# A two-layer expert and delta-rule kernel: column sums, lists sorted on TensorE, f32 weight gathers and accumulated results

## The edit

Attention A sums the normalized tokens by columns on PE (one matmul column per 128 features, accumulated over the tiles) and multiplies the sum by the two weight matrices as vectors. No weight table is written: each 1024x2048 expert matrix is gathered from f32 in two pieces straight into BF16 buffers, and expert 0 is loaded ahead of each expert stage. Instead of scattering the tokens, the kernel sorts the list: one-hot matrices built by DVE are multiplied on PE, and give for each sorted place its token, its result row and its probability. Turns gather their tokens by that list. Layer 2 starts with a matmul of the second bias, its eviction multiplies by the probability, and the result rows are scattered, in stage 1 to a table `y_d` with two rows for each token, in stage 2 added by the DMA to the output. The two rows of stage 1 are added in the recurrence by GpSimd; the normalization and gate logits of stage 2 are also computed there, two pipeline steps later. The convolution's diagonal matrices are built during the turns of stage 1. The core of the diff:

```diff
-    w1r_d = din("w1r", (1024, 16384))
-    w2r_d = din("w2r", (1024, 16384))
+    w1f_d = [din(f"w1f{i}", (1024, 8192)) for i in range(2)]
+    w2f_d = [din(f"w2f{i}", (1024, 8192)) for i in range(2)]
-    w1bfd = dint("w1bfd", [1024, 16384], BF16)
-    w2bfd = dint("w2bfd", [1024, 16384], BF16)
-    xs_d = dint("xs_d", [NTI * 128, D], BF16)
-    ys_d = dint("ys_d", [NTI * 128, D], F32)
+    xn_d = dint("xn_d", [T, D], BF16)
+    y_d = dint("y_d", [2 * T, D], F32)
...
+            ub = [*[b[:, 0:1] for b in pb], tf[:, 0:1], bf7[:, 0:1]]
+            pe.wait_ge(S["zm"], 1)
+            for t in range(NT):
+                pe.wait_ge(S["xn1"], t + 1)
                 for c in range(8):
+                    i = pe.matmul(ub[c], xn1[t % 3][:, c * 128:(c + 1) * 128], ones_bf[:, 0:1],
+                                  start=(t == 0), stop=(t == NT - 1))
+                i.then_inc(S["us1"], 1)
...
+                pe.wait_ge(S["rsb"], g + 1)
+                for s in range(2 * NT):
+                    i = pe.matmul(pb[3][:, 0:195], sA[:, 128 * s:128 * (s + 1)], sB[:, 195 * s:195 * (s + 1)],
+                                  start=(s == 0), stop=(s == 2 * NT - 1))
+                i.then_inc(S["rsm"], 1)
...
+                    s = "AB"[stream(k)]
+                    j = tile_of(k)
...
+                    for m in range(2):
+                        pe.matmul(pb[4 + m][:, :], oh8[0:8, j:j + 1].broadcast_to([8, 128]),
+                                  b2_s[0:8, m * 512:(m + 1) * 512], start=True, stop=False)
+                    pe.wait_ge(S["hevA"], 2 * n + 2)
+                    pe.wait_ge(S["hevV"], 2 * n + 2)
+                    for p in range(2):
+                        pe.wait_ge(S[f"gw2{s}{p}"], loads(k, g))
+                        w2 = w2p[stream(k)][p]
+                        for c in range(8):
+                            for m in range(2):
+                                i = pe.matmul(pb[4 + m][:, :], hT[k % 2][:, (8 * p + c) * 128:(8 * p + c + 1) * 128],
+                                              w2[:, c * D + m * 512:c * D + (m + 1) * 512],
+                                              start=False, stop=(p == 1 and c == 7))
+                        i.then_inc(S["ymm"], 1)
...
+            def gate(s, t):
+                if s == 6:
+                    pe.wait_ge(S["cgx"], t + 1)
+                    for c in range(8):
+                        i = pe.transpose(pbt[:, 128 * c:128 * (c + 1)], x3n[:, 128 * c:128 * (c + 1)], id_bf[:, :])
+                    i.then_inc(S["tw"], 1)
+                elif s == 8:
+                    pe.wait_ge(S["tr"], TU["h", t])
+                    for c in range(8):
+                        i = pe.matmul(tf[:, 0:8], x3T[:, 128 * c:128 * (c + 1)], wg_s[:, c * NE:(c + 1) * NE],
+                                      start=(c == 0), stop=(c == 7))
...
+                over = lambda x, m: x[:, :].unsqueeze(2).broadcast_to([128, 2 * NT, m])
+                sE3 = sE.rearrange("p (s j) -> p s j", j=NTI)
+                sB4 = sB.rearrange("p (s b j) -> p s b j", b=5, j=NTI)
+                v.tensor_tensor(sE3, iob[:, 128:167].unsqueeze(1).broadcast_to([128, 2 * NT, NTI]), over(sjb, NTI),
+                                ALU.is_equal).then_inc(S["dv"], d.up())
+                v.tensor_tensor(sA.rearrange("p (s m) -> p s m", m=128),
+                                iob[:, 0:128].unsqueeze(1).broadcast_to([128, 2 * NT, 128]), over(srb, 128), ALU.is_equal)
+                v.wait_ge(S["dv"], d.n)
+                for b, val in enumerate((hib, lob, pc1, pc2, pc3)):
+                    i = v.tensor_tensor(sB4[:, :, b, :], sE3, over(val, NTI), ALU.mult)
+                i.then_inc(S["rsb"], 1)
+                v.wait_ge(S["rsm"], g + 1)
+                v.tensor_copy(srt[:, :], pb[3][:, 0:195]).then_inc(S["dv"], d.up())
+                v.wait_ge(S["dv"], d.n)
+                v.scalar_tensor_tensor(yf[:, 0:NTI], srt[:, 0:39], 128.0, srt[:, 39:78], ALU.mult, ALU.add)
...
-                v.wait_ge(S["rl0"], 16 * (g + 1))
-                for t in range(NT):
-                    if t == 8:
-                        v.wait_ge(S["rl1"], 16 * (g + 1))
-                    v.wait_ge(S[f"ycg{t % 4}"], 32 * (4 * g + t // 4 + 1))
-                    rt = res[:, t * D:(t + 1) * D]
-                    y = ygt[t % 4]
-                    v.scalar_tensor_tensor(rt, y[:, 0:D], pr1[:, t:t + 1], rt, ALU.mult, ALU.add).then_inc(S["dv"], d.up())
-                    v.wait_ge(S["dv"], d.n)
-                    v.scalar_tensor_tensor(rt, y[:, D:2 * D], pr2[:, t:t + 1], rt,
-                                           ALU.mult, ALU.add).then_inc(S["cmb"], 1)
-                if g == 0:
-                    v.wait_ge(S["cmb"], NT)
-                    barrier(v, 2)
-
...
-            for i in range(8):
-                pool.dma_start(out=w1bfd[128 * i:128 * (i + 1), :],
-                               in_=w1r_d[128 * i:128 * (i + 1), :]).then_inc(S["wc1"], 16)
-            for i in range(8):
-                pool.dma_start(out=w2bfd[128 * i:128 * (i + 1), :],
-                               in_=w2r_d[128 * i:128 * (i + 1), :]).then_inc(S["wc2"], 16)
+            pool.wait_ge(S["lx5"], 16)
+            pool.dma_start(out=cols(wv_a), in_=rows(wvT)).then_inc(S["lwv"], 16)
+            pool.dma_start(out=cols(wo_a), in_=rows(woT)).then_inc(S["lwo"], 16)
+            pool.dma_start(out=w1p[0][0], in_=w1f_d[0][0:128, :]).then_inc(S["pfA"], 16)
+            pool.dma_start(out=w1p[0][1], in_=w1f_d[1][0:128, :]).then_inc(S["pfA"], 16)
+            pool.dma_start(out=w2p[0][0], in_=w2f_d[0][0:128, :]).then_inc(S["pfA"], 16)
+            pool.wait_ge(S["us1"], NT)
+            pool.dma_start(out=w2p[0][1], in_=w2f_d[1][0:128, :]).then_inc(S["pfA"], 16)
+            pool.wait_ge(S["abA"], 1)
+            pool.wait_ge(S["abV"], 1)
+            for t in POOL_T:
+                rt = res[:, t * D:(t + 1) * D]
+                pool.tensor_tensor(rt, rt, abc, ALU.add).then_inc(S["padd"], 1)
...
+                def weights(k, layer, piece):
+                    s, j = stream(k), tile_of(k)
+                    dst = (w1p if layer == 1 else w2p)[s][piece]
+                    pool.indirect_dma_start(
+                        out=dst, out_offset=None, in_=(t1 if layer == 1 else t2)[piece],
+                        in_offset=IndirectOffsetOnAxis(ap=widx[:, j:j + 1], axis=0),
+                        bounds_check=bc_w, oob_is_err=False).then_inc(S[f"gw{layer}{'AB'[s]}{piece}"], 16)
...
+                def tokens(k):
+                    j = tile_of(k)
+                    pool.indirect_dma_start(
+                        out=xin[k % NX], out_offset=None, in_=xn_d,
+                        in_offset=IndirectOffsetOnAxis(ap=xidx[:, j:j + 1], axis=0)).then_inc(S[f"xg{k % NX}"], 16)
+
+                def scatter(k):
+                    j = tile_of(k)
+                    off = IndirectOffsetOnAxis(ap=yidx[:, j:j + 1], axis=0)
+                    if g == 0:
+                        pool.indirect_dma_start(out=y_d, out_offset=off, in_=ysb[k % NY], in_offset=None,
+                                                bounds_check=bc_y, oob_is_err=False).then_inc(S[f"ys{k % NY}"], 16)
+                    else:
+                        if k > 0:
+                            pool.wait_ge(S[f"ys{(k - 1) % NY}"], 16 * ring(NY, k - 1, g))
+                        pool.indirect_dma_start(out=out, out_offset=off, in_=ysb[k % NY], in_offset=None,
+                                                compute_op=ALU.add).then_inc(S[f"ys{k % NY}"], 16)
+
+                pool.wait_ge(S["rte"], g + 1)
+                pool.wait_ge(S["pfA" if g == 0 else "pf2"], 64)
+                for k in range(NB):
+                    bias(k)
+                for piece in range(2):
+                    weights(0, 1, piece)
+                    weights(0, 2, piece)
+                if g == 0:
+                    pool.wait_ge(S["xn2"], NT)
+                    pool.wait_ge(S["x1s"], 16 * NT)
+                weights(2, 1, 0)
+                for b in range(4):
+                    pool.wait_ge(S[f"xns{b}"], 64)
+                pool.wait_ge(S["rix"], g + 1)
+                for k in range(NX):
+                    tokens(k)
+                weights(2, 1, 1)
+                weights(2, 2, 0)
+                weights(2, 2, 1)
+                for k in range(NTI + 1):
+                    n = NTI * g + k
+                    if k < NTI:
+                        nx = after(k)
+                        pool.wait_ge(S["hmm"], 4 * n + 2)
+                        if nx < NTI:
+                        pool.wait_ge(S["hmm"], 4 * n + 4)
+                        if nx < NTI:
+                            weights(nx, 1, 1)
+                        if k >= 1 and k + 3 < NTI:
+                            bias(k + 3)
+                        if k + NX < NTI:
+                            tokens(k + NX)
+                    if k > 0:
+                        nx = after(k - 1)
```

(124 more changed lines are left out.)

982 lines of the change are left out of this document (421 added, 561 removed).

## What the kernel has to compute

```python
x = x + attn_a(layernorm(x))     # softmax over a head axis of length 1, so every weight is 1:
                                 # each row gets Wo @ (sum over all tokens of Wv @ layernorm(x))
x = x + ffn(layernorm(x))        # 8 experts, the 2 likeliest of a token, 1024 -> 2048 -> 1024
x = x + attn_b(layernorm(x))     # causal convolutions, chunked delta rule, EMA, 4 heads
x = x + ffn(layernorm(x))        # the same expert weights again

def ffn(x):
    topk_p, topk_i = top_k(softmax(x @ Wg), 2)
    for each (token, e, p) in top_k:
        y[token] += p * (relu(x[token] @ W1[e] + b1[e]) @ W2[e] + b2[e])
```

## Baseline

| Quantity | Value |
|---|---|
| times of 3 runs, and their median | 3311.03, 3334.87, 3464.8 us; 3334.87 us |
| span of the profiled execution, slowest core (beside the times above) | 3325.6 us |
| spans of the eight cores | 3262.9 to 3325.6 us |
| busy: PE, PEld, DVE, ACT, POOL | 2068.3, 1564.9, 986.6, 718.8, 627.6 us |
| mean DMA rate, bytes written by the queues | 120 GB/s |
| HBM read, written | 928.50 MB, 185.34 MB |

### One profiled run, no edit

How to read it: one execution, slowest core, us unless ns; L and a number is a source line. 1 busy time by engine, 2 the same in 40 slices (tenths; PEclk the granted TensorE clock), 3 DMA queues, 4 the chain that set the end, 5 groups by cost and what they waited for, 6 DMA issues and landing times.

```text
span 3325.6 us, 54141 instructions; the slowest of 8 cores (3262.9 to 3325.6 us)
## 1 busy us (share of the span) xinstructions
PE 2068.3 (62%) x20816; PEld 1564.9 (47%) x20816; DVE 986.6 (30%) x2315; ACT 718.8 (22%) x1850; POOL 627.6 (19%) x848
## 2 busy tenths in 40 slices
PE   0370000022489999970199999999744299999970
PEld 0120000020357776750088888888622267767750
DVE  1412000033112222212445555555435022222214
ACT  1300000030011211110144554544413012211110
POOL 1000000004112222103322233232213112112204
PEclk9995555555799999985599999999955699999995
DMA  9999999999841112369600111100034741141269
GB/s 193 115 115 115 114 116 113 113 159 242 307 159 55 59 59 100 108 201 294 175 27 25 35 40 40 40 20 27 27 121 152 266 147 62 59 150 59 75 225 303
DMA packets 104427, 399.99 MB, mean 120 GB/s; under 512 B 33553, under 2 KB 34786, under 8 KB 99058
## 3 DMA queue, kind: packets, MB, share of 16 engines
q0 software_dynamic: 51520, 231.47, 35.8%
q1 hardware_dynamic: 52658, 165.06, 14.5%
HBM read 928.50 MB, written 185.34 MB: 335 GB/s over the span
## 4 chain that ended last, share of the span: by engine, by line
PE 52%; another core or an unknown queue 20%; DMA 12%; DVE 5%; ACT 3%; issue 3%; SPq 2%; POOL 2%; DVEq 0%; ACTq 0%; POOLq 0%
PE pb L516 16%; PE pb L500 15%; DMA w1A<-ys_d,posu 4%; PE pb L751 4%; PE pb L552 4%; DMA xall<-xs_d 4%; PE pb L770 2%; PE pbt L733 2%; SPq L327 1%; PE pbt L482 1%; PE pb L666 1%; DMA xs_d<-xall,posu 1%; DMA ioc_s<-ioc 1%; PE pb L653 1%
## 5 line engine op out<-in xcount | busy, mean ns | idle before, releaser
L442 PE MATMUL pbt<-id_bf,xall 128*128 128x128 bf16 x256 | 32.4, 306 | 515.1 <-ACT xall L853 514.8
L516 PE MATMUL pb<-w2A,xall 128*128 128x512 bf16 x1280 | 297.2, 393 | 9.4 <-DMA w2A<-w2bfd,widx 8.3
L1249 DVE TENSOR_SCALAR xall<-pb,b1c 128x128 bf16<-128x128 f32 x624 | 175.9, 344 | 419.8 <-PE pb L500 419.7
L500 PEld LDWEIGHTS pb<-xall,w1A 128*128 128x128 bf16 x5120 | 292.8, 98 | 11.7 <-issue 2.7
L500 PE MATMUL pb<-xall,w1A 128*128 128x128 bf16 x5120 | 296.1, 221 | 2.3 <-DVE xall L1228 2.3
L885 ACT ACTIVATE xall<-pb,b1c 128x128 bf16<-128x128 f32 x624 | 178.0, 368 | 499.3 <-PE pb L500 499.3
L500 PEld LDWEIGHTS pb<-xall,res 128*128 128x128 bf16 x4864 | 274.6, 98 | 12.3 <-issue 3.8
L500 PE MATMUL pb<-xall,res 128*128 128x128 bf16 x4864 | 277.8, 219 | 3.5 <-DVE xall L1228 3.5
L516 PE MATMUL pb<-res,xall 128*128 128x512 bf16 x1216 | 270.7, 381 | 0.0
L442 PEld LDWEIGHTS pbt<-id_bf,xall 128*128 128x128 bf16 x256 | 24.7, 137 | 518.3 <-issue 518.2
L1502 POOL DMA_INDIRECT b1c<-b1r,bidx x78 | 78.2, 1003 | 714.0 <-PE pb L500 497.6
(11 more groups left out here) (272 smaller groups left out, 3598.5 us busy)
## 6 DMA issues: line engine op xcount, KB each, us to landing
ys_d<-xall SPq DMA_DIRECT2D x78, 512.0 KB, 3.2
w1bfd<-w1r POOLq DMA_DIRECT2D x8, 4096.0 KB, 180.0
w2bfd<-w2r POOLq DMA_DIRECT2D x8, 4096.0 KB, 491.3
x_d<-res SPq DMA_DIRECT2D x48, 512.0 KB, 30.0
xall<-xs_d SPq DMA_DIRECT2D x78, 256.0 KB, 3.7
res<-x_d SPq DMA_DIRECT2D x4, 4096.0 KB, 22.6
xs_d<-zero SPq DMA_DIRECT2D x1, 9984.0 KB, 645.8
res<-x SPq DMA_DIRECT2D x1, 8192.0 KB, 51.6
```

Of the source, the lines that this page charges most:

```text
L442: i = pe.transpose(pts[t % 2][:, c * 128:(c + 1) * 128], xall[:, t * D + c * 128:t * D + (c + 1) * 128], id_bf[:, :])
L500: i = pe.matmul(pb[q][:, cc * 128:(cc + 1) * 128], w1[:, c * HF + (4 * q + cc) * 128:c * HF + (4 * q + cc + 1) * 128], xT[k % 2][:, c * 12 ...
L516: i = pe.matmul(pb[4 + m][:, :], hT[k % 2][:, c * 128:(c + 1) * 128], w2[:, c * D + m * 512:c * D + (m + 1) * 512], start=(c == 0), stop=( ...
L1249: i = v.tensor_scalar(hT[k % 2][:, m * 128:(m + 1) * 128], pb[q][:, cc * 128:(cc + 1) * 128], b1c[k % 4][:, m:m + 1], 0.0, ALU.add, ALU.max)
```

## On the chip

The edit saved 21.6% of the run time.

The changed kernel takes 0.7839 of the time of the kernel before (95% interval 0.7792 to 0.7886). The profiled execution took 2608.43 us, its longest span is 2606.9 us, on core 3. The forecast was 2475 us with a range to 2620, so the measured time lies 13 us inside the upper end of the range.

A forecast was written before the change was run, and what follows sets the result against it. It took the start as mostly idle PE behind full DMA engines, the expert stages as PE-bound, and summed 200 + 660 + 30 + 835 + 75 + 660 + 15 = 2475 us, against 3334.87, range 2360 to 2620.

The forecast's parts named there:

- start of the first turn: Ahead of the experts: loading x, two projection weights, two normalizations, routing and sorting; expert stage 1 starts at 200 us instead of 878.
- turns of stage 1: Expert stage 1, PE-bound: 617 us before, about 660 us with expert changes and the bias matmuls.
- hand-over to the recurrence: Between the stages: the 151 us combine falls to 30 us, as it moves into the recurrence.
- recurrence: Between the expert stages: it keeps its 816 us and gains some 20 from the combine moved in; 835 in the sum.
- list of stage 2: Ahead of expert stage 2: 175 us shrink to 75, since normalization and gate logits are done inside the recurrence.
- turns of stage 2: Expert stage 2, PE-bound: 594 us before, about 660 us with expert changes and the bias matmuls.
- end: After expert stage 2: the last 94 us fall to 15, since results are accumulated by the DMA.
- 50 us for the 16 MB of an expert: Expert weight loads in f32: some 50 us per expert, estimated from loading x, 8 MB in 51.6 us.
- some four changes at 20 to 25 us: Expert stages: a stream's next turn waits at an expert change, four or so changes at 20 to 25 us per stage.
- The strongest way to the other side: Expert turns take 28 us, not 15, all gathers and scatters on one queue; recurrence 950; 3454 us; slower 0.01.

## Looking back

### Why the prediction was right, and what it sized wrongly

**The main cause.** The largest single gain is at the start: the BF16 weight tables are no longer written before the first expert turn. Before, from 57 to 703 us, PE was busy for 91 us while the DMA engines were full. Attention A's own work, which ends with an addition on DVE, was done at 267 us, and DVE then stood until 702.6 us (kernel before, core 0: start, length, operation; in brackets the idle time before it):

```profile
248.01 19.22 DVE L1086 TENSOR_TENSOR res<-res,pb 128x512 f32<-128x512 f32 x32 [2.20 <-PE pb L431]
...
702.62 0.17 DVE L1113 MEMSET ones_bf<- 128x128 bf16 x1 [435.39 <-SPq L300]
```

With the tables put back into the changed kernel alone, the time rose from 2607.0 to 2999.6 us (0.9083 of the kernel before instead of 0.7839), and the first turn on core 3 came at 776.2 us instead of 247.0. So of the 21.6% that the change wins, 12.4% are the tables when everything else is in place, 393 to 411 us. The other 9.2%, some 300 us, are what the remaining parts bring with the tables kept. On core 3 they show as 103 us less ahead of the first turn, 100 and 82 us less around the two combining passes, 51 us less from the recurrence's first projection to stage 2, and 30 us more in the turns. No run takes these parts (the sorted list in place of scattered rows, no combining passes, a shorter attention A, gate logits of stage 2 inside the recurrence) apart.

**The parts help one another.** Without the tables but with all else as before, the old kernel won only 189 us (3113.3 us, ratio 0.9428), though the barrier ahead of expert stage 1 opened 436 us earlier: its routing and turns took longer, and PE waited 423.4 us for sorted token rows, against 204.9 before. So the tables are worth 5.7% taken out first and 12.4% taken out last, and the other parts 15.9% or 9.2%: which of the two is the larger depends on the order, and 6.7%, some 220 us, come only with both. The forecast laid out the changed kernel stage by stage and gave no part a price of its own, so it was not touched by this.

**Terms of the sum**, forecast and then measured on core 3:

| Term | forecast | measured |
|---|---|---|
| start of the first turn | 200 | 247 |
| turns of stage 1 | 660 | 659 |
| hand-over to the recurrence | 30 | 46 |
| recurrence | 835 | 860 |
| list of stage 2 | 75 | 106 |
| turns of stage 2 | 660 | 677 |
| end | 15 | 12 |
| sum | 2475 | 2607 |

- **Start, 200 us, and list of stage 2, 75 us.** These are the terms that the forecast made too small, by 78 of the 132 us. Ahead of the turns it counted the loads of x and of two projection weights, the normalizations, the routing and the sorting, but no expert weights, as if the expert loaded ahead were always the one that the first tile needs. By the reference's routing expert 0 has no tokens in stage 1 on core 3 (nor on cores 2, 4, 5 and 6), so its 16 MB were read for nothing and another 16 MB stood ahead of the tokens of turn 0. With expert 1 loaded ahead, core 3 started its first turn at 199.4 us and its span fell from 2606.9 to 2502.5 us, while cores 1 and 7, whose first tile is expert 0's, grew by 50 and 88 us. That exchange between cores is the proof. That 199.4 us meets the forecast's 200 so closely is luck, as the 200 was put down without a sum.
- **50 us for the 16 MB of an expert.** Right in size. On core 3, 176 to 284 us, eight pieces of 4 MB in f32 (2 MB written each) were landed: 8 × 4.19 MB in 108 us, 311 GB/s, 54 us an expert. The Trainium skill, page "HBM Reference", section "Specifications (TRN2)", gives about 358 GB/s for each of two cores that share a memory stack when both stream. The 311 GB/s of this trace lie below it, with token rows carried beside them, and so agree. But the row that the forecast took it from, 8 MB in 51.6 us, would by itself give 103 us for 16 MB; no row stood behind the halving, so the hit is in part luck.
- **Turns, 660 us each.** Right in sum (659 and 677), but made up otherwise, and so by luck. The forecast had some four changes at 20 to 25 us, which by themselves would have made 674 to 717 us of the 594 and 617 before. On core 3 stage 1 has two changes; they cost 33 us, and those of stage 2 cost 52, as leaving the gathers out showed (625.0 and 624.1 us). The bias matmuls cost 23 us a stage, and turn 1 lost another 30 us to a gather that moved nothing and stood in the queue behind the other list's weights. With BF16 tables, so half the bytes in the same order, the turns took 607 and 605 us. So the bytes are the cost. Another order did not help: with token rows put first, and the weights issued 19 us later for it, turn 1 started at 299.6 us instead of 284.0, and the kernel took 2628.71 us.
- **The accumulating scatter.** Not priced by itself. With stage 2's results scattered without adding, the turns of core 3 took 660.7 instead of 676.1 us. These 15 us are most of the difference between the two stages' 659 and 677.
- **Recurrence, 835 us.** It took 860, and the hand-over 46 instead of 30. On core 3 PE is busy for 756.7 us of it, against 742.3 in 815 us before, so 14 of the added 45 us are work of PE, which got the gate transposes and logits. The waits in the kept traces tell where most of the rest lies: PE now waits 16.2 and 15.1 us for two steps of DVE, in 14 and 15 of the 16 tiles (each under 2 us in all before), and DVE, which got stage 2's normalization, is busy for 481 us of the stretch instead of 409. That points to DVE's added work; GpSimd's additions stand beside it, and no run took either out, so the cause is not shown. The hand-over's 46 us begin with the last scatter of result rows, 13.5 us, and the load of the first rows from that table, 7.4 us, one after the other.
- **The strongest way to the other side**, turns of 28 us because all transfers share a queue, did not come: undisturbed turns follow one another every 15.2 us (14.5 before). Turns waited for transfers mainly at openings and changes.

### What to carry to other kernels

A table that is written once and read for only a few of its rows has to be priced against reading the source as it is: here, on core 3, the writing cost 529 us at the start and saved 160 us later. When such a part is removed, look at what then feeds from the same queue and how much slack its consumers have: the same step was worth 189 us in the old structure, with large pieces and a table of sorted rows, and 393 us in the new one, with half-size pieces and the list sorted on chip. A load ahead of data-dependent work should be checked for how often it hits on the slowest core: here another guess made that core 104 us shorter and another one 88 us longer.

### What the runs showed of the hardware

- A gather with every index out of range is not free: its semaphore came 32.05 us after its issue on core 3, behind other weight pieces of the same queue, in a kernel where it could move no row.
- With a copy from DRAM to DRAM that casts f32 to BF16 as the main traffic, 122 GB/s were written with a DMA share of 1.00 (87 to 700 us, with the tables put back); in the opening of stage 1, with cast gathers from DRAM into the buffers and token rows beside them, 170 GB/s were written at a share of 0.97.
- GpSimd stood 58.7 us in four waits for an accumulating scatter, up to 19.4 us each, in stage 2 of core 3, where experts change, and could not issue the weights behind it meanwhile.
